# Two graph layers on one core: a row-tiled edge network, types read by DMA, outputs by fours, and more picked source rows

**Profile.** One profiled execution on the slowest core, in us unless ns is written; L12 is line 12 of the kernel. 1 busy time (PEld: TensorE's weight loads), 2 busy tenths in 40 slices (PEclk: granted clock), 3 DMA queues, 4 the chain that ended last, 5 costly groups with the idle time before them and its releaser, 6 DMA issues.

```text
span 1932.2 us, 39504 instructions
## 1 busy us (share of the span) xinstructions
PE 1692.3 (88%) x13836; PEld 1447.6 (75%) x13836; DVE 1095.3 (57%) x1895; ACT 342.7 (18%) x1210; POOL 1360.6 (70%) x1454
## 2 busy tenths in 40 slices
PE   5899999999999999999966988889888988898885
PEld 4677777777777777777745877778777877787775
DVE  5666666656665665666455555555555555555552
ACT  6121221222121222222122111111111111111111
POOL 5777777676766767676726777777777777777773
PEclk8899999999999999999987989899899889999896
DMA  6222222222222222222212222112122112222212
GB/s 191 67 59 58 59 54 54 53 56 53 55 53 54 54 53 55 54 54 53 59 32 62 53 53 53 52 53 53 52 53 53 52 53 53 52 52 53 53 52 62
DMA packets 116439, 110.95 MB, mean 57 GB/s; under 512 B 79430, under 2 KB 93082, under 8 KB 116270
## 3 DMA queue, kind: packets, MB, share of 16 engines
q0 software_dynamic: 45568, 93.41, 18.4%
q1 hardware_dynamic: 70830, 17.01, 4.3%
HBM read 105.49 MB, written 4.83 MB: 57 GB/s over the span
## 4 chain that ended last, share of the span: by engine, by line
PE 35%; POOL 34%; issue 16%; DVE 8%; ACT 3%; DVEq 2%; DMA 1%; POOLq 0%; ACTq 0%; SPq 0%
POOL got L529 34%; PE psum L1233 13%; PE psum L1216 9%; DVE prod L988 6%; PE psum L1207 6%; PE psum L1248 3%; DVEq L936 2%; PE psum L1277 2%; ACT xT L681 1%; PE psum L1258 1%; ACT idx_c L619 1%; ACT got L711 1%; DMA got<-table,idx_c 0%; DMA table<-rows_out 0%; DMA xs<-in_x 0%
## 5 line engine op out<-in xcount | busy, mean ns | idle before, releaser
L529 POOL DMA_INDIRECT got<-table,idx_c x1424 | 1344.6, 944 | 537.5 <-issue 421.2
L1233 PE MATMUL psum<-is_src,table 125*128 125x256 f16 x4800 | 553.6, 274 | 9.2 <-DVE is_src L959 9.2
L1233 PEld LDWEIGHTS psum<-is_src,table 125*128 125x128 f16 x4800 | 468.4, 99 | 71.6 <-issue 9.5
L988 DVE TENSOR_TENSOR prod<-psum,got 128x512 f32<-128x512 f32 x404 | 250.9, 683 | 295.1 <-PE psum L1216 282.6
L1405 PE MATMUL psum<-oc,got 128*128 128x168 f32 x1416 | 273.3, 355 | 106.4 <-DMA got<-table,idx_c 106.4
L959 DVE TENSOR_TENSOR is_src<-psum,node_id 125x3328 f16<-125x3328 f16 x192 | 349.1, 1819 | 3.3
L1405 PEld LDWEIGHTS psum<-oc,got 128*128 128x128 f32 x1416 | 247.4, 224 | 116.8 <-issue 103.0
L1216 PE MATMUL psum<-fc_bd,hid 128*128 128x256 f32 x808 | 201.3, 394 | 1.1 <-DVE prod L988 0.7
L1248 PEld LDWEIGHTS psum<-prod,oc 128*64 128x64 f32 x1616 | 175.5, 138 | 34.7 <-issue 34.7
L1248 PE MATMUL psum<-prod,oc 128*64 128x128 f32 x1616 | 199.9, 277 | 0.6 <-ACT sums L635 0.6
L1250 PE MATMUL psum<-prod,oc 128*63 128x128 f32 x1616 | 199.8, 277 | 0.0
(11 more groups left out here) (110 smaller groups left out, 1238.4 us busy)
## 6 DMA issues: line engine op xcount, KB each, us to landing
got<-table,idx_c POOLq DMA_INDIRECT x1424
src_b<-src_row SPq DMA_DIRECT2D x1, 3232.0 KB, 12.2
ea_c<-in_edge_attr SPq DMA_DIRECT2D x100, 32.0 KB
ea_c<-in_edge_attr SPq DMA_DIRECT2D x101, 16.0 KB
xs<-in_x SPq DMA_DIRECT2D x5, 280.0 KB
table<-rows_out SPq DMA_DIRECT2D x5, 280.0 KB
table<-hn SPq DMA_DIRECT2D x5, 280.0 KB
out<-hn SPq DMA_DIRECT2D x5, 280.0 KB
```

Of the source, the lines that this page charges most:

```text
L529: pool.indirect_dma_start(out=got[:, k, t, :], out_offset=None, in_=table, in_offset=bass.IndirectOffsetOnAxis(ap=idx_c[:, k, t:t + 1], ax ...
L988: last = nc.vector.tensor_tensor(o, w[:, :, j:j + 2, :], v, ALU.mult)
L1233: last = nc.tensor.matmul(psum[:, bank, at:at + cols], table_16[:, b, part, :], is_src[:, b, c:c + cols], start=(b == 0 and part == 0), st ...
```

**Starting point.**

| what | before |
|---|---|
| time, median of 3 runs (lowest to highest) | 1932.88 us (1932.34 to 1937.14) |
| the profiled execution | 1934.05 us, its span 1932.2 us |
| busy in the span: PE, DVE, ACT, POOL | 1692.3, 1095.3, 342.7, 1360.6 us |
| first pass, 500 to 700 us: PE, DVE, POOL busy; granted clock | 187.91, 121.23, 140.56 us of 200; 1.00 |
| second pass, 1400 to 1600 us: PE, DVE, POOL busy; granted clock | 176.39, 105.18, 151.15 us of 200; 0.92 |
| chain that ended last, largest shares by engine | PE 35%, POOL 34%, issue 16%, DVE 8% |

**Reference program.**

```python
h = relu(layernorm(x))
# layer 0: an edge network scales the source's row of every edge
s, v = linear(h)                                      # lin1
w = (silu(edge_attr_8 @ fc_w1) * c) @ fc_w2           # 8 -> 64 -> 128 for each edge
mid = products of w, edge_attr_4, s[src], v[src]
x = x + lin2(segment_sum(mid, dst))
h = relu(layernorm(x))
# layer 1: eight bases, mixed by the type of the edge
coef = w_comp[edge_type]                              # 32 types, 8 bases
msg = sum over b of (h[src] @ weight[b]) * coef[:, b]
x = x + relu(segment_sum(msg * edge_weight, dst) + bias)
```

**Change tried.**

- Attributes: the eight edge attributes of a pair are loaded by one DMA and turned by one transpose, one pair ahead.
- Row-tiled edge network: the first product is four of 32 rows x 128 columns a chunk, the second eight of 64 rows x 128 columns, in place of four each with block-diagonal weights (64 rows x 128, 128 rows x 256). They alternate between row groups and write two banks. VectorE's four multiplications a chunk become eight of half the size.
- Types: DMAs broadcast the type rows from DRAM; TensorE's spreading and ScalarE's selecting go away.
- Outputs: in the second pass the eight products with the bases run once for four chunks, not for two.
- Picks: 3 and 2 tiles in turn a pair in the first pass, 3 in the second, in place of 2. The source numbers for them are loaded per pair.
- In even steps the first product of the edge network comes ahead of the turned sums.

```diff
+PICK_FIRST = TILES - 2
+PICK_MAX = 3
+PICKS0 = (3, 2)
+PICKS1 = (3, 3)
...
-                for t in range(tiles):
+                for t in tiles:
                     pool.indirect_dma_start(
...
+            for n in range(2):
+                picked_src = src_f[:, HALF * (1 - n):HALF * (2 - n)].rearrange("c (e k) -> c k e", k=K)
+                picked_src = picked_src[:, 2 * (1 - n):2 * (2 - n), :]
...
-                for part, j in enumerate((0, 2, 2, 2)):
-                    o = products[:, :, :, part, :]
-                    v = got[:, k, :, MUL * part:MUL * (part + 1)].unsqueeze(2).broadcast_to([128, TILES, 2, MUL])
-                    last = nc.vector.tensor_tensor(o, w[:, :, j:j + 2, :], v, ALU.mult)
+                for part, j in enumerate((0, 2, 2, 2)):
+                    for h in range(H):
+                        v = have[:, h, :, :, MUL * part:MUL * (part + 1)].unsqueeze(3).broadcast_to([128, 2, 2, 2, MUL])
+                        last = nc.vector.tensor_tensor(
...
-                for v in range(TILES // 2):
-                    last = nc.tensor.matmul(psum[:, 1, v * 128:(v + 1) * 128], fc1_bd[:, v, :], xT[:, s, :],
-                                            start=True, stop=True)
+                for u in range(2):
+                    for j in range(2):
+                        rows_ = slice(64 * s + 32 * j, 64 * s + 32 * j + 32)
+                        last = nc.tensor.matmul(psum[:, HID_BANK + j, u * 128:(u + 1) * 128], fc1_bd[rows_, u, :],
+                                                xT[rows_, :], start=True, stop=True)
...
-                    last = nc.tensor.matmul(psum[:, W_BANK + v // 2, (v % 2) * 256:(v % 2 + 1) * 256],
-                                            hid[:, s, v, :], fc2_bd[:, :], start=True, stop=True)
+                    for b in range(2):
+                        rows_ = slice(HID * b, HID * (b + 1))
+                        last = nc.tensor.matmul(psum[:, W_BANK + b, v * FEAT:(v + 1) * FEAT], hid[rows_, s, v, :],
+                                                fc2_two[rows_, :], start=True, stop=True)
...
-                    turn_attributes(m * 2 + 1, 1, m, r)
-                    turn_sums(m * 2 - 2, r)
-                    hidden(m * 2 + 1, 1, r)
+                    hidden(m * 2 + 1, 1, m, r)
+                    turn_sums(m * 2 - 2, r)
...
-            def spread_types(i, s, k4, r):
-                pe.wait_ge(sel_ready, chunks_done(i, r))
-                for k in range(K):
-                    last = nc.tensor.matmul(psum[32 * k:32 * k + 32, 2 * s, 0:H * 128], sel_c[:, k4, :],
-                                            et_rows[:, k:CHUNK:K], start=True, stop=True)
-                last.then_inc(typ_done, 1)
...
-                    outputs(p1, BASES, w_base, m - 1, r)
+                    if out is not None:
+                        outputs(p1, BASES, w_base, out, r)
```

More of the change, by code:

```diff
@@ L84, with picked_tiles, gathered_tiles @@
 PAD_HIGH = 8192.0
+def picked_tiles(n, k):
+    return min(n, 2) if k % 2 == 0 else n - min(n, 2)
+def gathered_tiles(n, k):
+    here = picked_tiles(n, k)
+    return range(TILES - here) if k % 2 == 0 else range(here, TILES)
 def gnn_two_layers(nc, x, src, dst, ea4, ea8, etype, eweight, lin1_s, lin1_v, fc1, fc2, lin2_s, lin2_v,
                    weight, w_comp, bias, table0, table1, src_row, out):
+    src_pairs = nc.dram_tensor("src_pairs", [PAIRS, 4 * 128], FP16, kind="Internal").ap()
+    type_row = nc.dram_tensor("type_row", [CHUNKS, CHUNK], BF16, kind="Internal").ap()
     ctx = ExitStack()
@@ L291, in gnn_two_layers @@
         src16_out = sem("src16_out")
-        src_b_in = sem("src_b_in")
+        type_out = sem("type_out")
+        typ_in = [sem(f"typ_in{k}") for k in range(GOT)]
         turned = sem("turned")
-        sel_ready = sem("sel_ready")
-        typ_done = sem("typ_done")
         typ1_done = sem("typ1_done")
@@ L305, in gnn_two_layers @@
         y_out = sem("y_out")
-        N_WEIGHTS = TILES + 2 + 8
-        EARLY_POOL = 5
+        N_WEIGHTS = 2 * TILES + 2 + 8
+        EARLY_POOL = 4
         AGG0 = 6
@@ L332, in chunks_done, with ea4_loads, pairs_in, pairs_turned @@
             return r * CHUNKS + i + 1
-        def ea_loads(slot, m, r, loads):
+        def ea4_loads(slot, m, r, loads):
             return 16 * (r * (PAIRS + 3 if slot == 0 else PAIRS) + m + loads)
+        def pairs_in(m, r, loads=1):
+            return 16 * (r * (PAIRS + 3) + m + loads)
+        def pairs_turned(m, r):
+            return r * (PAIRS + 1) + m + 1
         def quad_uses(k, q, r):
@@ L358, in picks, with rows_in @@
             return picks_before(p, m, r) + 1
+        COPIES0 = tuple(-(-n // 2) for n in PICKS0)
+        def rows_in(q, slot, r):
+            return (r * (PICKED0 // 2) + q - 1) * sum(COPIES0) + sum(COPIES0[0:slot + 1])
         def outs_done(p, u, r):
@@ L400, in _ @@
             sp.wait_ge(zeroed, EARLY_POOL)
-            for t in range(TILES):
-                sp.dma_start(fc1_bd[8 * t:8 * t + 8, t // 2, HID * (t % 2):HID * (t % 2 + 1)], fc1).then_inc(w_in, 16)
+            for t in range(2 * TILES):
+                half = t % 4 // 2
+                sp.dma_start(fc1_bd[8 * t:8 * t + 8, t % 2, HID * half:HID * (half + 1)], fc1).then_inc(w_in, 16)
             store_table0(0)
             for n in range(2):
-                sp.dma_start(fc2_bd[HID * n:HID * (n + 1), 128 * n:128 * (n + 1)], fc2).then_inc(w_in, 16)
+                sp.dma_start(fc2_two[HID * n:HID * (n + 1), :], fc2).then_inc(w_in, 16)
             s0, s1 = lin2_s[0:MUL, :], lin2_s[MUL:2 * MUL, :]
@@ L436, in load_last, with load_sources, load_types @@
                                  t[e:EDGES, :].rearrange("(p k) c -> p (k c)", p=1)).then_inc(s_in, 16)
+            def load_sources(p, m, slot, r, free=True):
+                row = src_pairs[bass.ds(m, 1), 0:PICK_MAX * 128].rearrange("a e -> (a e)").partition_broadcast(NB)
+                if free:
+                    sp.wait_ge(p.sources_in, picks_before(p, m, r) - 1)
+                sp.dma_start(src_b[:, slot, :], row).then_inc(p.src_b_in[slot], 16)
+            def load_types(i, k, r, free=True):
+                types = [type_row[bass.ds(i, 1), 256 * n:256 * (n + 1)].rearrange("a e -> (a e)")
+                         .partition_broadcast(RELS) for n in range(K)]
+                if free:
+                    sp.wait_ge(typ1_done, chunks_done(i - GOT, r))
+                for n in range(K):
+                    sp.dma_start(typ_b[RELS * n:RELS * (n + 1), k, :], types[n]).then_inc(typ_in[k], 16)
             def load_weights1():
@@ L446, in load_pass @@
             def load_pass(r):
+                first = isinstance(r, int)
+                load_pair(0, r, False)
                 load(0, 0, r, False)
                 load(1, 1, r, False)
[L449 to L454, removed]
+                if first:
+                    sp.wait_ge(src16_out, 32)
@@ L455, in load_pass, with pair @@
+                load_sources(p0, 2, 0, r, not first)
+                load_sources(p0, 3, 1, r, not first)
+                def pair(m, slot, sources=True):
+                    load_pair(m, r)
                     for s in range(2):
                         load(m * 2 + s, s, r)
-                load_last(r)
+                    if sources:
+                        load_sources(p0, m + 2, slot, r)
+                pair(1, 1, False)
+                if first:
+                    load_weights1()
@@ new lines, in load_pass, with load_pass1, start @@
+                with sp.Fori(1, LAST_PICKING) as q:
+                    for slot in range(2):
+                        pair(q * 2 + slot, slot)
+                with sp.Fori(LAST_PICKING, QUADS) as q:
+                    for slot in range(2):
+                        pair(q * 2 + slot, slot, False)
+                load_last(r)
+            def load_pass1(r):
+                first = isinstance(r, int)
+                def start():
+                    for k in range(GOT):
+                        load_types(k, k, r, not first)
+                    for slot in range(2):
+                        load_sources(p1, slot, slot, r, not first)
+                if first:
+                    sp.wait_ge(type_out, 16)
+                    sp.wait_ge(p0.sources_in, PICKED0)
+                start()
+                if first:
+                    store_table1()
+                with sp.Fori(1, QUADS) as q:
+                    for slot in range(2):
+                        load_sources(p1, q * 2 + slot, slot, r)
+                        for s in range(2):
+                            k = 2 * slot + s
+                            load_types(q * GOT + k, k, r)
+                load_types(LAST, 0, r)
@@ L459, in _, with store_table1 @@
+            def store_table1():
+                for g in range(GROUPS):
+                    sp.wait_ge(n1.normed, (g + 1) * GB)
+                    for a, b in SPRAYED:
```

(169 more changed lines are left out.)

288 lines of the change are left out of this document (154 added, 134 removed).

**Effect.** Change in run time: -4.8%.

The kernel after takes 1840.48 us (median of 4 runs, 1836.42 to 1845.26), the kernel before 1932.61 us beside it: a ratio of 0.9521, 95% interval 0.951 to 0.9533. The profiled execution of after has a span of 1837.6 us, 94.6 us less than before.

The account below looks back on a forecast made before the run. TensorE was taken to bound the first edge pass and GpSimd's gathers the second. First pass -50 us, second -25 us and preparation perhaps +5 us led to 1864 us, range 1812 to 1918.

Parts of the forecast that it names:

- First pass, forecast -50 us: First edge pass: a pair falls from 18.9 to 17.8 us, over 47 pairs -50 us.
- The wait for the attributes: First pass: the wait for the turned attributes, copied earlier now, gives about 0.4 us a pair.
- -1.1 us a pair: First pass: sum of TensorE's gains and the added picks, about -1.1 us, to 17.8 us a pair.
- don't bind: First pass: 13.5 gathers need 16.6 us a pair, under the predicted 17.8 us, so gathers are not the limit.
- the price I set on the picks: First pass: picking 2.5 lists in place of 2 costs TensorE 1.5 us a pair.
- Second pass, forecast -25 us: Second edge pass: 13 gathers lower GpSimd's floor to 16.2 us, TensorE takes over near 17.0; over 49 pairs -25 us.
- the wait for the longer comparison: Second pass: TensorE waits for a longer comparison, beyond about 16.5 us of work a pair; no separate size given.
- VectorE's product in eight pieces: +1.1 us a pair, mostly hidden: First pass: splitting VectorE's product into eight pieces costs VectorE 1.1 us more a pair, mostly hidden.
- Preparation, +5 us on GpSimd: Before the first gather: preparation on GpSimd may cost 5 us.
- The way to slower: First pass: row tiles run serially with whole weight loads; with picks it adds 90 us, about 2000 us; slower 0.10.

**Why the prediction was right, and where its steps were off.**

The forecast was 1864 us, between 1812 and 1918, and faster; measured were 1840.5 us against 1932.6 us. The terms of the forecast, -50, -25 and +5 us, add up to 1863 us, so 92 us were gained where some 69 were forecast.

**The main cause** of the 92 us is that row tiling takes 2.4 us of TensorE's work from every pair of the first edge pass (second edge-network product 3.8 to 2.3 us, first 2.3 to 1.4 us), in the pass that TensorE sets. With both products put back without tiles, and all else of the change kept, the kernel took 1946.0 us: 106 us more, and 12 us more than before. The row tiles did not bring the 92 us by themselves. The second product's tiles alone, in the kernel before, gave 25 us. A wait removed with them gave as much again: ScalarE's copy of the turned attributes stood behind an index list that waits for VectorE; moved ahead of it alone, it gave 27.5 us, and with the second product's tiles 55 us, where the first pass reached the floor of its gathers. The extra picks then lowered that floor, in both passes: with two picks a pair the changed kernel took 1886.9 us, 46 us more.

**First pass, forecast -50 us, measured -73.3 us.** This is the term that was mis-sized. I gave each product 1.0 us a pair, less than half, as weight loads stay. The first gave 0.9 us, but the second 1.5 us: its 16 half-height instructions for a chunk pass in 1.09 us of the chain of waits, 68 ns each. Instructions of the same form that stay in one row group took 144 ns each, in the first product of the kernel before (one bank) and in that of the changed kernel with its tiles taken out (two banks). Each weight load is recorded at 187 ns, so the loads and products of the two row groups overlap. The Trainium skill, page "TensorEngine Tiling (Array Packing)", section "Key Properties", says that different tiles can load weights and multiply in parallel; this trace agrees, with those 68 ns for 144. Its section "Theoretical Speedup" puts two row groups at up to 2x; here the second product ran 3.8 / 2.3 = 1.65x faster. The wait for the attributes was put at 0.4 us a pair, 19 us over 47 pairs; with that copy moved ahead alone, in the kernel before, the pass got 24.6 us shorter. The new order in even steps, with the first edge-network product ahead of the turned sums, I had not priced: undone alone in the changed kernel, it made the pass 29.5 us longer. I also counted too few pairs, 47 and in the second pass 49: 101 chunks are 50.5 pairs, and my -1.1 us a pair would have been -56 us. In the stretch from 300 to 800 us a pair went from 18.9 to 17.0 us, over the whole pass only from 18.7 to 17.2 us (944.1 and 870.8 us over 50.5), as its ends run at another pace: in the kernel before GpSimd was at its floor from 50 to 250 us, 151.4 us busy of 200.

**The gathers of the first pass "don't bind".** This held only just, and the price I set on the picks beside it was wrong. I set 17.8 us of TensorE's work against 16.6 us for 13.5 gathers. The 16.6 us were too low: I had divided 105.0 us of issue by all 371 gathers, but only 344 of them waited for issue, 0.30 us each, so a gather needs 1.25 us and 13.5 need 16.9 us. TensorE's pair came to 17.0 us, and GpSimd waited for something other than its issue only 9.3 us of 500. Still TensorE set the pace: from 150 to 850 us the profile lists no wait of TensorE or VectorE for a gathered row, and the chain of waits runs through TensorE's products. With 14 gathers, 17.5 us, it is the other way round: with two picks a pair in the changed kernel the chain of its first pass was nothing but gathers and their issue. So the picks there are no mere cost of 1.5 us a pair, as I counted them, but worth 23.6 us of the first pass.

**Second pass, forecast -25 us, measured -25.3 us.** The mechanism held: 13 gathers lower the floor to 16.2 us, TensorE takes over at 17.0 us a pair, and the wait for the longer comparison is there, 38.5 us in 600. That the number came out to 0.3 us is partly luck. Per pair the picks cost 3.3 us more, not 2.8 (from 196.8 us over 34.4 pairs to 318.3 us over 35.2), and the sums by target, for which I had no term, cost 1.4 us less (6.4 to 5.0 us; an instruction went from 354 to 308 ns, the granted clock between 1400 and 1600 us from 0.92 to 0.96). So TensorE worked 15.8 us a pair, not 16.5, and idled 1.2 us. With two picks a pair the pass lasted 884.1 us, as before, so all of the gain goes with the third pick. The types and outputs taken from TensorE brought nothing of their own, as the gathers set that pass; they are room for the picks. That they are needed for it was not tried.

**VectorE's product in eight pieces: +1.1 us a pair, mostly hidden.** The durations add up to that, 8 x 413 - 4 x 683 = 572 ns a chunk, but they overlap: VectorE was busy 160.8 / 470 x 8 = 2.74 us a chunk with them, before 131.7 / 212 x 4 = 2.48 us, so they cost 0.5 us a pair. Hidden they were: the kernel before with these pieces, the second product's tiles and the attribute copy moved ahead ran its first pass at the gathers' floor.

**Preparation, +5 us on GpSimd.** This step failed: +10.6 us were measured, and not there. GpSimd sat idle 19.9 us before its first gather, waiting for the store of the first table, in place of 10.0 us. In the chain of waits of the kernel after, ahead of the first pass (start us, us, what):

```profile
27.51 0.41 SPq L442
...
27.96 1.02 SPq L405
...
29.02 10.09 DMA table<-rows_out
```

Behind the new stores of source numbers and types (L442 is the types'), one store of that table is on the path for 10.09 us. In the kernel before the stores on that path took 2.5 to 3.1 us each. What slows it was not tried.

**Between the passes** 6.7 us were gained, for which I had no term.

**The way to slower**, row tiles running one after the other, is ruled out by the 2.3 us a pair of the second product, which had been 3.8 us.

**What to carry to other kernels.**

When one engine sets a stage and another has a floor 7% below it (here, in a pair of the first pass, 18.9 us of TensorE with its waits and 17.5 us of gathers), relieving the first pays only down to that floor, so price both and move work back to the relieved engine in the same change. Parts that are worth nothing alone, like taking work from an engine that doesn't set its stage, may be the room that such a move needs; here that was not tried. And look in an in-order engine's stream for a short copy that stands behind a long wait: moving one 0.26 us copy forward gave 27.5 us.

**What was not expected of the hardware.**

- TensorE's half-height fp32 products (64 rows x 128 columns) in two row groups pass at 68 ns an instruction, although each weight load is recorded at 187 ns; the same form within one row group took 144 ns.
- A gather of 128 rows took on average 0.94 us, and 0.30 us of issue, in every run and both passes, with the DMA share at 0.20 as at 0.28; a pass at the gathers' limit is 1.25 us times their number.
- With the second product's tiles alone in the kernel before, the granted clock of the first pass fell from 1.00 to 0.96, and the picks paid: in one stretch, after TensorE had waited 1.14 us, the clock stood at 0.50 (1.2 GHz) and 50 picks' products took 7.27 us in place of 5.63. A pick's product went from 113 to 122 ns on average, while that of the sums by target stayed at 123 ns.
- A store of the first table took 10.09 us right behind the new stores of source numbers (two of 25 KB) and types (202 KB), where it had taken 2.5 to 3.1 us. What slowed it was not tried.
